# Weighing an expert's silu before the product with its up half: GpSimd and VectorE change places in a fused post-norm block

## The chip, the core and the metric

The kernel runs on one core of a Trainium2 chip. The metric is the device time of one execution in microseconds (us), the median of several runs. A core has engines that take their own instructions in order and meet through semaphores: TensorE (PE, with its weight loads as PEld), VectorE (DVE), ScalarE (ACT), GpSimd (POOL) and SyncE (SP), which issues the DMAs here.

## The reference, cut to what matters

Eight batches of 512 tokens by 128 channels pass an attention block, a layer norm, a mixture of experts and a second layer norm. The part that the change touches is the mixture of experts: one shared expert and 64 routed ones, of which each token has six.

```python
shared = silu(x @ sg_w.T) * (x @ su_w.T) @ sd_w.T
# comb: weight of each token for each expert, from a top-k router
h = silu(einsum('th,eih->eti', x, eg_w)) * einsum('th,eih->eti', x, eu_w)
routed = einsum('eti,ehi,te->th', h, ed_w, comb)
return (shared + routed).reshape(B, S, H)
```

All is in 32-bit floats. The kernel computes each product of matrices as three matmuls over a high and a low part of both operands.

## The kernel before, in words

The eight batches run one after the other; their mixture of experts sets the frame. A batch has NS = 33 steps, one for each unit of 128 hidden rows: step 0 is the shared expert, steps 1 to 32 hold two routed experts each. All tiles are 128 partitions by 512 tokens.

In a step, TensorE makes the gate half (three matmuls, `gate_up`, L341) and the up half (three more), each into a bank of PSUM. ScalarE takes silu of the gate half into `silu` (`gate_act`, L578). VectorE multiplies it by the up half from PSUM into `prod` (`product`, L873; instruction L887). GpSimd multiplies that by the token weights `comb` of the two experts into `hid` (`scale`, L794; L800, "the weighing"). ScalarE casts `hid` to its high part `hid_hi` (`hidden_hi`, L586; L592, "the cast"), VectorE subtracts to get the low part `hid_lo` (`hidden_lo`, L899; L901, "the rest"), and TensorE adds three matmuls of the down projection into `y_ps` (`down`, L362). Step 0 has no weighing: its product goes straight into `hid`. The last step of the last batch is weighed on VectorE (`scale_last`, L890). The buffers `silu`, `prod` and `hid` are three deep each (R = 3) and are parts of one tensor, `work`.

The order of each engine's queue is written by hand. In step s TensorE has gate(s), up(s), then down(s - 3) (LAG = 3); the last step of a batch has down(29) and down(30), and down(31) and down(32) come in the first two steps of the next batch. ScalarE has silu(s), then the cast of s - 1. VectorE has the product of s, then the rest of s - 1. GpSimd has the weighing of s. The gate and up banks are used in turn by two units, so gate(s) waits for silu(s - 2) and up(s) for the product of s - 2; steps 0 and 18 borrow banks of the attention part.

Between these, at places (step, AHEAD / AMID / BEHIND) that the tables PE_AT, ACT_AT, POOL_AT and DVE_AT (L257 to L287) give, the engines do the attention and the router of the next batch, and the second norm of the batch before: projections and key/value norms in steps 1 to 11 (the roots by iteration on VectorE, steps 5 to 8), rest of kn on GpSimd (10, BEHIND), attention in 13 to 16 (`add_x` on VectorE at (16, AMID), on which gate(18) waits), its feed-forward with gelu at 18, the layer norm in 22 to 26, the router in 28 to 32. The router's weights are turned by TensorE at (1, AMID) of the batch that uses them and copied to `comb` by ScalarE there (`take_weights`, L594); the weighing of step 1 waits for that copy. The last batch has no attention work beside it. Batches 1 to 6 run in a loop of two batches an iteration.

Of the kernel before, what the change touches and what calls it, by code (L numbers as in the profile page):

```python
# [6 lines left out]
def post_ln_block(  # L7
# [38 lines left out]
    NS = moe_w.shape[2] // P  # L46
# [3 lines left out]
    PIECES = [(0, 0), (1, 0), (0, 1), (1, 1), (0, 2), (2, 0), (2, 1), (2, 2), (1, 2)]  # L50
# [6 lines left out]
    R = 3  # L57
# [4 lines left out]
    with ctx:  # L62
# [12 lines left out]

        work = sb("work", [P, 3 * R, T])
        silu = [work[:, i, :] for i in range(R)]
        prod = [work[:, 2 * R + i, :] for i in range(R)]
        hid = [work[:, R + i, :] for i in range(R)]
        stage = [work[:, 3 * i:3 * i + 3, :].rearrange("p a t -> p (a t)")[:, 0:PC * P]  # L80
                 .rearrange("p (j h) -> p j h", h=P) for i in range(3)]
# [127 lines left out]
        def wait(eng, which, value):  # L209

            if not (isinstance(value, int) and value <= 0):
                eng.wait_ge(which, value)

        def chunks_done(b, step):

            return b * NS + (step + 1)
# [23 lines left out]
        def scaled_done(b, step):  # L240

            return b * (NS - 1) + step

        def halves(t):

# [330 lines left out]
        def _(act):  # L576

            def gate_act(b, side, first, step):  # L578
                act.wait_ge(s_gate, chunks_done(b, step))
                if first and step == 0:  # L580
                    act.wait_ge(s_wlo, len(PIECES) - 2)
                wait(act, s_prod, chunks_done(b, step - R))
                act.activation(silu[step % R], banks(side, step)[0][:, :], ACT.Silu)\  # L583
                    .then_inc(s_silu, 1)

            def hidden_hi(b, step):  # L586
                if step == 0:
                    act.wait_ge(s_prod, chunks_done(b, 0))
                else:
                    act.wait_ge(s_scaled, scaled_done(b, step))  # L590
                wait(act, s_down, chunks_done(b, step - R))
                act.copy(hid_hi[step % R][:, :], hid[step % R]).then_inc(s_hhi, 1)  # L592

# [199 lines left out]
        def _(pool):  # L793
            def scale(b, step):  # L794

                pool.wait_ge(s_prod, chunks_done(b, step))  # L796
                if step == 1:
                    pool.wait_ge(s["comb"], b + 1)
                wait(pool, s_hlo, chunks_done(b, step - R))
                pool.tensor_tensor(hid[step % R], prod[step % R], comb[:, :],  # L800
                                   ALU.mult).then_inc(s_scaled, 1)

            def rest(out, whole, hi, done):
# [18 lines left out]
            def rest_piece(k):  # L822
                m, part = PIECES[k]
                pool.wait_ge(s_whi, k + 1)
                wait(pool, s_wlo, k)
                rest(moe_lo[m][:, part * PC * P:(part + 1) * PC * P],
                     stage[k % 3].rearrange("p j h -> p (j h)"),
                     moe_hi[m][:, part * PC * P:(part + 1) * PC * P], s_wlo)
# [31 lines left out]
            rest_piece(6)  # L860
            rest_piece(7)
            rest_piece(8)
            batch(0, 0, True, False)
            with pool.Fori(1, NB - 1, 2) as b:
                batch(b, 1, False, False)
# [4 lines left out]
        @block.vector  # L870
        def _(dve):

            def product(b, side, first, step):  # L873

                dve.wait_ge(s_silu, chunks_done(b, step))
                dve.wait_ge(s_up, chunks_done(b, step))
                if step == 0:
                    wait(dve, s_hlo, chunks_done(b, -R))
                    if first:
                        dve.wait_ge(s_wlo, len(PIECES) - 1)  # L880
                else:
                    if first and step == 1:
                        dve.wait_ge(s_wlo, len(PIECES))

                    wait(dve, s_scaled, scaled_done(b, step - R) if step > R
                         else scaled_done(b - 1, NS - R + step % R))
                dve.tensor_tensor((hid if step == 0 else prod)[step % R], silu[step % R],  # L887
                                  banks(side, step)[1][:, :], ALU.mult).then_inc(s_prod, 1)

            def scale_last(b, step):  # L890

                dve.wait_ge(s_prod, chunks_done(b, step))
                dve.wait_ge(s["comb"], b + 1)
                dve.wait_ge(s_scaled, scaled_done(b, step - 1))
                wait(dve, s_hlo, chunks_done(b, step - R))
                dve.tensor_tensor(hid[step % R], prod[step % R], comb[:, :],
                                  ALU.mult).then_inc(s_scaled, 1)

            def hidden_lo(b, step):  # L899
# [275 lines left out]
            def batch(b, side, first, last):  # L1175
                for step in range(NS):
                    between(b, side, first, last, (step, AHEAD))
                    product(b, side, first, step)
                    if last and step == NS - 1:
                        scale_last(b, step)  # L1180
                    between(b, side, first, last, (step, AMID))
                    if step >= 1:
                        hidden_lo(b, step - 1)
                    elif not first:
                        hidden_lo(b - 1, NS - 1)
                    between(b, side, first, last, (step, BEHIND))
# [171 lines left out]
```

## Time and profile before

| what | value |
|---|---|
| time, median of 3 runs | 792.91 us (790.02 to 794.6) |
| span of the profiled execution | 785.3 us |
| PE busy | 696.3 us (89%) |
| DVE busy | 657.6 us (84%) |
| ACT busy | 428.3 us (55%) |
| POOL busy | 422.8 us (54%) |
| mean granted TensorE clock | 0.973 of full speed |

The span runs from the first to the last instruction of the profiled execution; the time of a run holds some us more around it. Busy time counts an instruction from start to end, time in which it is held by another engine included. Matmuls overlap, so their durations (0.39 us) are longer than their distance (0.23 us). A line of the timeline gives the start, the duration, engine and line of an instruction, what it writes and reads, and in brackets the idle time of the engine before it with what is taken to have ended it.

### The profile page before, as it was taken

To read this page: it belongs to the slowest core of one execution; us is meant where nothing else is said; L and a number is where in the kernel's file an instruction comes from. 1 tells how busy PE (TensorE), PEld (TensorE's weight loads), DVE (VectorE), ACT (ScalarE), POOL (GpSimd) and SP (SyncE) were. 2 spreads that over 40 slices of the span, in tenths; PEclk is the share of its full clock that TensorE was granted. 3 is DMA by queue.
4 is the path that set the end of the run, shared out by engine and by line. 5 is a ranking of instruction groups with operands and counts; after the bars stand their busy time and mean duration, and the time that the engine had idled before them with its cause. 6 is when DMAs were issued, how large, how long until landed. Compare 5 with 4: busy or idle time off the path is not lost.

```text
span 785.3 us, 11495 instructions
## 1 busy us (share of the span) xinstructions
PE 696.3 (89%) x3049; PEld 542.0 (69%) x3049; DVE 657.6 (84%) x1268; ACT 428.3 (55%) x867; POOL 422.8 (54%) x287
## 2 busy tenths in 40 slices
PE   7669889898998889897998989978898979989994
PEld 6557667676776667675776767756676857768873
DVE  6888987989888988879879898879888898787675
ACT  4335457454765457554664547544575546645653
POOL 4535556546554565536564556534656455646662
PEclk8987999999999999999999999999999999999998
DMA  6320000000010000000001000000000000000000
GB/s 220 103 70 1 0 15 0 1 1 1 1 28 2 0 2 1 28 2 0 1 0 28 0 0 1 27 3 0 0 0 27 1 0 1 0 15 0 1 5 23
DMA packets 7159, 11.90 MB, mean 15 GB/s; under 512 B 576, under 2 KB 4672, under 8 KB 7104
## 3 DMA queue, kind: packets, MB, share of 16 engines
q1 hardware_dynamic: 6816, 11.04, 4.4%
q10 hardware_dynamic: 288, 0.30, 0.2%
q14 instruction: 42, 0.34, 0.2%
q8 instruction: 13, 0.21, 0.1%
HBM read 9.25 MB, written 2.10 MB: 14 GB/s over the span
## 4 chain that ended last, share of the span: by engine, by line
issue 56%; POOL 22%; DVE 9%; PE 9%; ACT 2%; POOLq 1%; DMA 1%; DVEq 0%; ACTq 0%; SPq 0%
POOL work L800 21%; DVE work L887 1%; POOL kn L804 1%; DVE tmp L946 1%; PE y_ps L325 1%; DMA xt<-x_t_in 1%; ACT hid_hi L592 1%; POOLq L796 1%; PE y_ps L326 1%; DVE left L1100 1%; PE y_ps L327 1%; PE up_ps L327 1%; PE gate_ps L325 1%; PE gate_ps L326 0%; PE up_ps L325 0%
## 5 line engine op out<-in xcount | busy, mean ns | idle before, releaser
L800 POOL TENSOR_TENSOR work<-work,comb 128x512 f32<-128x512 f32 x255 | 377.7, 1491 | 314.2 <-DVE work L887 290.3
L901 DVE TENSOR_TENSOR hid_lo<-work,hid_hi 128x512 fp32r<-128x512 f32 x264 | 260.8, 988 | 65.6 <-ACT hid_hi L592 64.5
L592 ACT CAST hid_hi<-work 128x512 fp32r<-128x512 f32 x264 | 164.2, 622 | 221.3 <-POOL work L800 215.3
L887 DVE TENSOR_TENSOR work<-work,up_ps 128x512 f32<-128x512 f32 x248 | 168.7, 680 | 20.7 <-ACT work L583 6.4
L583 ACT ACTIVATE work<-gate_ps 128x512 f32<-128x512 f32 x248 | 147.9, 596 | 42.3 <-PE gate_ps L327 41.5
L325 PE MATMUL y_ps<-hid_hi,moe_hi 128*128 128x512 f32 x264 | 111.1, 421 | 49.4 <-ACT hid_hi L592 47.2
L325 PEld LDWEIGHTS y_ps<-hid_hi,moe_hi 128*128 128x128 f32 x264 | 49.9, 189 | 84.1 <-ACT hid_hi L592 67.5
L327 PE MATMUL y_ps<-hid_hi,moe_lo 128*128 128x512 f32 x264 | 105.2, 399 | 0.0
L326 PE MATMUL y_ps<-hid_lo,moe_hi 128*128 128x512 f32 x264 | 104.7, 397 | 0.0
L325 PE MATMUL up_ps<-xn_hi,moe_hi 128*128 128x512 f32 x248 | 100.2, 404 | 4.5 <-DVE work L887 4.3
L325 PE MATMUL gate_ps<-xn_hi,moe_hi 128*128 128x512 f32 x248 | 99.0, 399 | 0.0
L326 PE MATMUL gate_ps<-xn_lo,moe_hi 128*128 128x512 f32 x248 | 98.1, 395 | 0.0
L326 PE MATMUL up_ps<-xn_lo,moe_hi 128*128 128x512 f32 x248 | 97.7, 394 | 0.0
L327 PE MATMUL up_ps<-xn_hi,moe_lo 128*128 128x512 f32 x248 | 97.5, 393 | 0.0
L327 PE MATMUL gate_ps<-xn_hi,moe_lo 128*128 128x512 f32 x248 | 97.3, 393 | 0.0
L325 PEld LDWEIGHTS up_ps<-xn_hi,moe_hi 128*128 128x128 f32 x248 | 46.7, 188 | 24.6 <-DVE work L887 15.3
L327 PEld LDWEIGHTS y_ps<-hid_hi,moe_lo 128*128 128x128 f32 x264 | 50.2, 190 | 11.9
L325 PEld LDWEIGHTS gate_ps<-xn_hi,moe_hi 128*128 128x128 f32 x248 | 47.2, 190 | 10.4
L327 PEld LDWEIGHTS gate_ps<-xn_hi,moe_lo 128*128 128x128 f32 x248 | 46.8, 189 | 10.7
L327 PEld LDWEIGHTS up_ps<-xn_hi,moe_lo 128*128 128x128 f32 x248 | 46.7, 188 | 10.6
L326 PEld LDWEIGHTS y_ps<-hid_lo,moe_hi 128*128 128x128 f32 x264 | 50.3, 190 | 5.5
L326 PEld LDWEIGHTS gate_ps<-xn_lo,moe_hi 128*128 128x128 f32 x248 | 46.9, 189 | 10.2
(179 smaller groups left out, 905.4 us busy)
## 6 DMA issues: line engine op xcount, KB each, us to landing
work<-moe_w_in SPq DMA_DIRECT2D x9, 704.0 KB, 4.1
xt<-x_t_in SPq DMA_DIRECT2D x8, 256.0 KB, 2.7
out<-z_out SPq DMA_DIRECT2D x8, 256.0 KB, 2.3
shared<-proj_in SPq DMA_DIRECT2D x1, 352.0 KB, 3.2
row<-rows_in ACTq DMA_DIRECT2D x1, 288.0 KB, 5.6
col<-cols_in ACTq DMA_DIRECT2D x1, 7.0 KB, 3.4
```

The costliest lines, as they stand in the source:

```text
L325: pe.matmul(out, w_hi, m_hi, start=start, stop=False)
L326: pe.matmul(out, w_hi, m_lo, start=False, stop=False)
L327: return pe.matmul(out, w_lo, m_hi, start=False, stop=stop)
L583: act.activation(silu[step % R], banks(side, step)[0][:, :], ACT.Silu)\
L592: act.copy(hid_hi[step % R][:, :], hid[step % R]).then_inc(s_hhi, 1)
L796: pool.wait_ge(s_prod, chunks_done(b, step))
L800: pool.tensor_tensor(hid[step % R], prod[step % R], comb[:, :], ALU.mult).then_inc(s_scaled, 1)
L804: pool.tensor_tensor(out, whole, hi, ALU.subtract).then_inc(done, 1)
L887: dve.tensor_tensor((hid if step == 0 else prod)[step % R], silu[step % R], banks(side, step)[1][:, :], ALU.mult).then_inc(s_prod, 1)
L901: dve.tensor_tensor(hid_lo[step % R][:, :], hid[step % R], hid_hi[step % R][:, :], ALU.subtract).then_inc(s_hlo, 1)
L946: last = dve.scalar_tensor_tensor(r, y, -0.5, y, ALU.mult, ALU.mult)
L1100: last = dve.match_replace(left[:, t, :], top[:, t, :], masked[:, t, :], 0.0)
```

## The change

In each expert unit with a weighing, GpSimd multiplies the output of silu by the token weights into `weighed` (the buffers that were `prod`), and VectorE's product of that with the up half comes behind it and writes `hid`, which the cast reads. The waits follow: the weighing waits for silu in place of the product; the product waits for the weighing and the up half; the cast waits for the product in place of the weighing; silu's buffer is free when the weighing has read it, the buffer of the weighed silu when the product has read it, and `hid` when the rest has read it. Step 0 stays as it was. For the last unit VectorE does both, the weighing first.

```diff
-        prod = [work[:, 2 * R + i, :] for i in range(R)]
+        weighed = [work[:, 2 * R + i, :] for i in range(R)]
...
+        def scaled_before(b, step):
+
+            return scaled_done(b, step - R) if step > R else scaled_done(b - 1, NS + step - R)
...
-                wait(act, s_prod, chunks_done(b, step - R))
+                if step == R:
+                    act.wait_ge(s_prod, chunks_done(b, 0))
+                else:
+                    wait(act, s_scaled, scaled_before(b, step))
                 act.activation(silu[step % R], banks(side, step)[0][:, :], ACT.Silu)\
                     .then_inc(s_silu, 1)
 
             def hidden_hi(b, step):
-                if step == 0:
-                    act.wait_ge(s_prod, chunks_done(b, 0))
-                else:
-                    act.wait_ge(s_scaled, scaled_done(b, step))
+                act.wait_ge(s_prod, chunks_done(b, step))
...
-                pool.wait_ge(s_prod, chunks_done(b, step))
+                pool.wait_ge(s_silu, chunks_done(b, step))
                 if step == 1:
                     pool.wait_ge(s["comb"], b + 1)
-                wait(pool, s_hlo, chunks_done(b, step - R))
-                pool.tensor_tensor(hid[step % R], prod[step % R], comb[:, :],
+                wait(pool, s_prod, chunks_done(b, step - R))
+                pool.tensor_tensor(weighed[step % R], silu[step % R], comb[:, :],
                                    ALU.mult).then_inc(s_scaled, 1)
...
+            pool.wait_ge(s_wlo, len(PIECES))
             batch(0, 0, True, False)
...
-            def product(b, side, first, step):
-
-                dve.wait_ge(s_silu, chunks_done(b, step))
-                dve.wait_ge(s_up, chunks_done(b, step))
+            def product(b, side, first, last, step):
+
                 if step == 0:
-                    wait(dve, s_hlo, chunks_done(b, -R))
+                    dve.wait_ge(s_silu, chunks_done(b, 0))
                     if first:
                         dve.wait_ge(s_wlo, len(PIECES) - 1)
                 else:
-                    if first and step == 1:
-                        dve.wait_ge(s_wlo, len(PIECES))
-
-                    wait(dve, s_scaled, scaled_done(b, step - R) if step > R
-                         else scaled_done(b - 1, NS - R + step % R))
-                dve.tensor_tensor((hid if step == 0 else prod)[step % R], silu[step % R],
+                    if last and step == NS - 1:
+                        scale_last(b, step)
+                    dve.wait_ge(s_scaled, scaled_done(b, step))
+                dve.wait_ge(s_up, chunks_done(b, step))
+                wait(dve, s_hlo, chunks_done(b, step - R))
+                dve.tensor_tensor(hid[step % R], (silu if step == 0 else weighed)[step % R],
                                   banks(side, step)[1][:, :], ALU.mult).then_inc(s_prod, 1)
...
             def scale_last(b, step):
 
-                dve.wait_ge(s_prod, chunks_done(b, step))
+                dve.wait_ge(s_silu, chunks_done(b, step))
                 dve.wait_ge(s["comb"], b + 1)
                 dve.wait_ge(s_scaled, scaled_done(b, step - 1))
-                wait(dve, s_hlo, chunks_done(b, step - R))
-                dve.tensor_tensor(hid[step % R], prod[step % R], comb[:, :],
+                wait(dve, s_prod, chunks_done(b, step - R))
+                dve.tensor_tensor(weighed[step % R], silu[step % R], comb[:, :],
                                   ALU.mult).then_inc(s_scaled, 1)
...
-                    product(b, side, first, step)
-                    if last and step == NS - 1:
-                        scale_last(b, step)
+                    product(b, side, first, last, step)
```

## Rows read from the trace of the kernel before

**Rows 1.** Page, totals: busy us, share, instructions; and busy time by stretch.

```profile
span 785.3 us, 11495 instructions
PE 696.3 (89%) x3049; PEld 542.0 (69%) x3049; DVE 657.6 (84%) x1268; ACT 428.3 (55%) x867; POOL 422.8 (54%) x287
...
450.00:540.00 90.00, 81.41 (x360) 63.01 (x359) 75.85 (x149) 50.75 (x105) 47.81 (x33) 0.98 0.02 7
```

**Rows 2.** Groups by line: busy us, mean ns, idle before and its releaser.

```profile
L800 POOL TENSOR_TENSOR work<-work,comb 128x512 f32<-128x512 f32 x255 | 377.7, 1491 | 314.2 <-DVE work L887 290.3
L901 DVE TENSOR_TENSOR hid_lo<-work,hid_hi 128x512 fp32r<-128x512 f32 x264 | 260.8, 988 | 65.6 <-ACT hid_hi L592 64.5
```

**Rows 3.** Timeline, plain steps of the last batch.

```profile
716.07 0.39 PE L325 MATMUL gate_ps<-xn_hi,moe_hi 128*128 128x512 f32 x1
...
716.96 0.60 ACT L583 ACTIVATE work<-gate_ps 128x512 f32<-128x512 f32 x1 [0.51 <-DVE work L887]
...
717.02 2.95 POOL L800 TENSOR_TENSOR work<-work,comb 128x512 f32<-128x512 f32 x2 [1.23 <-DVE work L887]
...
718.14 0.39 PE L325 MATMUL gate_ps<-xn_hi,moe_hi 128*128 128x512 f32 x1
...
719.39 1.13 DVE L901 TENSOR_TENSOR hid_lo<-work,hid_hi 128x512 fp32r<-128x512 f32 x1 [1.00 <-ACT hid_hi L592]
...
720.45 0.67 DVE L887 TENSOR_TENSOR work<-work,up_ps 128x512 f32<-128x512 f32 x1
...
721.04 0.68 DVE L901 TENSOR_TENSOR hid_lo<-work,hid_hi 128x512 fp32r<-128x512 f32 x1
...
723.64 0.39 PE L325 MATMUL y_ps<-hid_hi,moe_hi 128*128 128x512 f32 x1
```

**Rows 4.** Timeline, a rest that TensorE waits for, in step 24.

```profile
403.46 0.68 DVE L901 TENSOR_TENSOR hid_lo<-work,hid_hi 128x512 fp32r<-128x512 f32 x1
...
404.28 0.47 PE L325 MATMUL y_ps<-hid_hi,moe_hi 128*128 128x512 f32 x1
...
405.05 0.39 PE L325 MATMUL gate_ps<-xn_hi,moe_hi 128*128 128x512 f32 x1
```

**Rows 5.** Timeline, root iterations: a held rest, the first and last of four TensorE waits.

```profile
356.64 1.80 DVE L901 TENSOR_TENSOR hid_lo<-work,hid_hi 128x512 fp32r<-128x512 f32 x1
...
358.59 0.48 PE L325 MATMUL y_ps<-hid_hi,moe_hi 128*128 128x512 f32 x1 [1.05 <-ACT hid_hi L592]
...
369.94 0.47 PE L325 MATMUL y_ps<-hid_hi,moe_hi 128*128 128x512 f32 x1 [1.05 <-ACT hid_hi L592]
```

**Rows 6.** Timeline, start of a batch, step 1.

```profile
431.44 0.69 DVE L887 TENSOR_TENSOR work<-work,up_ps 128x512 f32<-128x512 f32 x1 [0.20 <-ACT work L583]
...
431.79 0.59 ACT L597 COPY comb<-a_ps 128x512 f32<-128x512 f32 x1 [0.53 <-PE a_ps L467]
...
432.54 1.29 POOL L800 TENSOR_TENSOR work<-work,comb 128x512 f32<-128x512 f32 x1 [5.48 <-ACT comb L597]
...
433.12 0.69 DVE L913 TENSOR_TENSOR kv_room<-a_ps,row 128x512 f32<-128x512 f32 x1 [1.00 <-PE a_ps L382]
```

**Rows 7.** Timeline, silu and product of step 16, and gate of step 18.

```profile
382.60 0.64 ACT L583 ACTIVATE work<-gate_ps 128x512 f32<-128x512 f32 x1
...
383.59 0.67 DVE L887 TENSOR_TENSOR work<-work,up_ps 128x512 f32<-128x512 f32 x1
384.19 0.67 DVE L1021 TENSOR_TENSOR shared<-xt,a_ps 128x512 f32<-128x512 f32 x1
...
385.48 0.40 PE L325 MATMUL a_ps<-xn_hi,moe_hi 128*128 128x512 f32 x1
```

**Rows 8.** Timeline and stretches, end of a batch (the stretch's 0.57 is the granted clock).

```profile
423.56 1.55 DVE L901 TENSOR_TENSOR hid_lo<-work,hid_hi 128x512 fp32r<-128x512 f32 x1 [0.33 <-ACT hid_hi L592]
...
425.26 0.73 PE L325 MATMUL y_ps<-hid_hi,moe_hi 128*128 128x512 f32 x1 [2.40 <-ACT hid_hi L592]
...
425.00:429.00 4.00, 3.74 (x10) 2.99 (x11) 3.93 (x17) 1.49 (x4) 1.27 (x1) 0.57 0.01 4
```

## What the change will do to the time, predicted

> **What bounds the kernel now.** I read the page's busy totals first. TensorE is busy 696.3 of 785.3 us and VectorE 657.6 [rows 1], so one of the two is late nearly everywhere, and a share over the span cannot say which. The groups by line come next [rows 2]. The weighing on GpSimd has a mean of 1491 ns and the rest `hid_lo` on VectorE one of 988. Alone the weighing takes 1.29 us [rows 6] and `hid_lo` 0.68 us [rows 4]; the means are longer because one is held while the other runs. In [rows 3] a `hid_lo` that starts inside a pair of weighings (717.02 + 2.95 = 719.97) lasts 1.13 us and ends at 720.52, 0.55 us after the pair; the 1.80 us one of [rows 5] is of the same kind. The product reads one operand from PSUM and keeps its 0.67 us.
>
> Then I read the timeline at two kinds of place. In the last batch, which has no attention work beside it, TensorE starts a gate group every 2.07 us (716.07, 718.14), which is its nine matmuls at 0.23 us: there TensorE is the bound and nothing else costs [rows 3]. GpSimd runs its weighings in pairs, VectorE its two rests behind the pair. In the other batches a step takes 2.73 us on average: the 90 us stretch of [rows 1] holds 33 GpSimd instructions, which is one batch of 33 steps. There TensorE shows idle time ahead of `y_ps`: four times in the root iterations, from 358.59 to 369.94, 3.3 us in sum [rows 5], and 2.40 us at the batch's end, 425.26 [rows 8]. The releaser named is the cast, but by the order of the queues what is waited for is the `hid_lo` of the same unit, which ended just before (356.64 + 1.80 = 358.44). So in those stretches VectorE, with its inserted work and held by GpSimd, is late and TensorE waits for it. Behind the 2.40 us wait the granted clock is 0.57 over 4 us, that is, mostly the 1.2 GHz level, which costs 0.43 x 4 = 1.7 us.
>
> **The change, part by part.** No instruction is added or removed: 255 weighings stay on GpSimd, the eight unweighed products of step 0 and the very last unit's weighing stay on VectorE. What changes is who waits for whom. Before: silu, product, weighing, cast, rest. After: silu, weighing, product, cast, rest. The chain from silu to `hid_lo` has the same five durations. The DMAs and SP's queue are not touched; GpSimd's early wait for the split weights is for its own work, which is done by then: nothing.
>
> *What is taken out.* The weighing needs VectorE's product no more. Where VectorE is busy with other work, the weighing is done early and the cast follows the product at once instead of 1.29 us later.
>
> *What is put in.* VectorE takes its work in order. Its product could start as soon as silu and the up half were there, and up is only three matmuls behind gate, out (716.07 + 5 x 0.23 + 0.39 = 717.61) as silu ends (717.56) [rows 3]. Now it starts no sooner than 0.07 + 1.29 + 0.07 = 1.43 us after silu (a hand-over between engines takes 0.04 to 0.14: gate's end 716.92 to 716.96 [rows 3], 404.14 to 404.28 [rows 4]), and later by what a rest holds the weighing up (2.95 - 2 x 1.29 = 0.37 in that pair). Behind the product in VectorE's queue stand `hid_lo` of the unit before and all attention work of that step; TensorE waits for the product two units on (its up bank), ScalarE for its cast, and ScalarE's next silu stands behind that cast. So a wait of about 1.3 us is put ahead of every hand-over that goes through VectorE. It costs nothing where VectorE is later than that anyway, and all of it where another engine is waiting for that hand-over.
>
> The Trainium skill ("SBUF — State Buffer", Who interferes with whom) says that a VectorE instruction with two SBUF inputs and a GpSimd instruction that reads SBUF exclude each other for their whole length, whichever starts first, while one with a single SBUF input does not contend. The held rests and the undisturbed products agree. What this would make of the change by itself is the first rival below.
>
> *Plain steps (last batch).* I walk one unit from the end G of its gate group: 716.07 + 2 x 0.23 + 0.39 = 716.92 [rows 3]. Silu ends at G + 0.64, the weighing at G + 2.00; the product follows the rest of an earlier unit; the weighing two periods T later holds this unit's `hid_lo`, which ends at G + 2T + 2.00 + 0.55. TensorE wants it at G + 3T + 0.52 (723.64 is 6.72 behind G) and starts 0.14 behind the release [rows 4]. At T = 2.07 that is 6.69 + 0.14 against 6.73: 0.1 us late; today this unit's rest is done at 721.72, 1.9 us early. The loop closes over two units: `hid_lo`'s end 404.14 to the end of the next gate group (405.05 + 2 x 0.23 + 0.39 = 405.90) 1.76, silu 0.64, weighing 0.07 + 1.29, rest 0.55, together 4.31 us or 2.16 a unit. Some 27 plain steps by 0.09: +2.4 us. Bounds: 0, if the order on the port comes out better than in my walk, and 11, if each step were 0.4 longer (the serial order below).
>
> *Start of a batch.* The weighing of step 1 waits for `comb` (copied from 431.79 on, weighing at 432.54), while VectorE has started that product at 431.44 and goes on [rows 6]. After the change this product stands behind the weighing: 432.54 + 1.29 + 0.07 = 433.90, 2.5 us later. 1.0 us of it lies in time in which VectorE waits today for a projection (433.12). Left: 1.5 us, and the 1.43 us ahead of each later product keeps VectorE that late until its own work is the bound. Bounds: 0 to 2.5.
>
> *Root iterations and kn (steps 5 to 13).* In both orders VectorE and the shared port set the pace: a product, a rest, the iterations and a hold of about 1.1 us a step (1.80 - 0.68) [rows 5]. The weighing no longer waits for the product, but silu of unit s+2 stands in ScalarE's queue behind the cast of unit s, so the weighing again comes up as VectorE reaches its two-operand work. I take no gain, and +0.3 for the weighing of step 11, which stands behind GpSimd's rest of kn and now holds VectorE's product too. Bounds: -3.3 (the four TensorE waits vanish) to +1.5.
>
> *The attention chain (steps 14 to 27).* Here steps wait for hand-overs: `add_x` follows the product of step 16, and TensorE's gate group of step 18 waits for it [rows 7]. Silu of step 16 ends at 383.24, the product starts at 383.59, `add_x` at 384.19 (done 384.86), the gate group at 385.48 without a wait, with some 0.5 us to spare. With 1.43 in place of the 0.35, `add_x` comes 1.1 us later, and up to 2.4 if the batch's lateness adds to it. The same happens behind gelu (silu, product and up bank of the next units) and in the root of the LayerNorm. Three hand-overs at about 1.1, less what TensorE has to spare: +2.0, between 0 and +4.
>
> *End of a batch.* VectorE is the bound in the router's steps. `hid_lo` of step 30 waits 0.33 us for a cast that waits for GpSimd and is held for 1.55 - 0.68 = 0.87; TensorE waits 2.40 us for it [rows 8]. With the weighing done early both go: -1.2 us. The 1.7 us at the lower clock may go with it; I count that in the low bound alone.
>
> The sum: 1.5 + 0.3 + 2.0 - 1.2 = +2.6 us for each of the seven batches with attention work, 18.2, and 2.4 in the last: +20.6. The span 785.3 becomes 805.9; the runs' median of 792.91 stands 7.6 us above the profiled span, which is the time around it. **Forecast 813 us.**
>
> **The rivals.** *Faster: the port.* The weighing of unit s+1 runs beside the product of unit s, which it does not hold; `hid_lo` goes back from 988 towards 680 ns, and TensorE's 3.3 us of waits in steps 5 to 13 and the 1.2 at the end go in seven batches: 31 us, 762 us; at half that 777. For it: 0.31 us of the mean rest is hold [rows 2]. Against it: there are as many weighings as before, and ScalarE's queue paces them. The page on SBUF named above would put the gain here, since it lets the product through.
>
> *No change.* The 1.43 us fall into VectorE's idle time, 785.3 - 657.6 = 128 us [rows 1], and gain and loss cancel: 789 to 797 us. For it: the 1.9 us to spare in plain steps. Against it: the hand-overs of the attention chain have 0.5.
>
> *Much slower: the serial order.* If `hid_lo` gets the port ahead of the weighing each time, a step is hand-over, product, rest and weighing in a row, 0.07 + 0.60 + 0.60 + 1.29 = 2.56: 11 us more in the last batch where I have 2.4, and with the upper bounds of the attention and batch-start parts (+4.5 a batch) about 838. It decides from where a step lasts over 2.37 us, since then the next silu lets the weighing start (T - 1.29 behind the last one) only after the product's end (0.48 + 0.60 behind it).
>
> That the weighing would not move at all is excluded: it waits for nothing of its unit's product any more.
>
> **How the numbers follow.** Forecast 0.64 (798 to 828), no change 0.14, faster 0.15, much slower 0.07. The seven batches at +0.5 to +4.5 and the last at +2.4 give 799 to 827; taking in the case of no change, the range is 790 to 828. A measurement of this kernel can tell about 0.5%, 4 us, from no change: faster 0.15, same 0.13, slower 0.72.
>
> **What would show it.** Right: VectorE's product waits mostly for GpSimd, which it hardly does now; GpSimd waits for silu; gate groups in the last batch come every 2.1 to 2.2 us; the gate group of step 18 shows a wait; the wait at a batch's end is nearer 1 us. Wrong: mean `hid_lo` under 0.85 us, plain gate groups still at 2.07, or the four waits from 358 to 370 gone. The forecast fails most easily if the lateness at a batch's start is absorbed in the steps behind it, or if the lower clock goes in every batch.

## The result, and the profile after

The changed kernel takes 804.68 us (median of 5 runs, 803.31 to 808.07) against 792.91 us (789.86 to 795.13): a ratio of 1.017 with a 95% interval of 1.013 to 1.021. It is slower, by 11.8 us between the medians; the forecast was 813 us.

The page of the changed kernel: totals, then groups by line (busy us, mean ns, idle before and what ended most of it). The weighing is now L804, the product L890, the cast L596, the rest L904, silu L590.

```profile
span 806.3 us, 11303 instructions
PE 711.1 (88%) x3049; PEld 535.3 (66%) x3049; DVE 672.7 (83%) x1268; ACT 436.3 (54%) x867; POOL 390.4 (48%) x287
...
L804 POOL TENSOR_TENSOR work<-work,comb 128x512 f32<-128x512 f32 x255 | 348.1, 1368 | 362.6 <-ACT work L590 294.9
L904 DVE TENSOR_TENSOR hid_lo<-work,hid_hi 128x512 fp32r<-128x512 f32 x264 | 258.2, 978 | 3.7 <-ACT hid_hi L596 3.6
L890 DVE TENSOR_TENSOR work<-work,up_ps 128x512 f32<-128x512 f32 x248 | 168.6, 680 | 93.6 <-POOL work L804 90.4
...
L329 PE MATMUL y_ps<-hid_hi,moe_hi 128*128 128x512 f32 x264 | 115.5, 437 | 29.2 <-DVE hid_lo L904 25.6
L329 PE MATMUL up_ps<-xn_hi,moe_hi 128*128 128x512 f32 x248 | 102.3, 412 | 24.6 <-DVE work L890 24.6
```

Against [rows 2], VectorE's waiting has moved by one instruction: the rest waited 64.5 us for the cast and now 3.6; the product waited 3.4 us for the weighing (in the view below) and now 90.4. The sum of the two goes from 67.9 to 94.0. The rest itself is hardly shorter (978 ns, 988 in [rows 2]), so the hold between the two engines is still there. It has moved, though: counted in order, 33 rests a batch, the mean rest goes from 1.37 to 0.96 us in steps 5 to 13 of the first seven batches, from 0.85 to 0.96 in steps 14 to 27, and from 0.88 to 1.27 in the last batch.

The waits of the changed kernel (engine and line waited for: us in total, times, longest), first those that the change made longer:

```profile
POOL work L804 <- ACT work L590: 294.9, 205, 5.7
...
DVE work L890 <- POOL work L804: 90.4, 63, 3.9
...
PE y_ps L329 <- DVE hid_lo L904: 25.6, 36, 2.8
...
PE up_ps L329 <- DVE work L890: 24.6, 36, 1.2
...
ACT att_hi L654 <- DVE shared L1024: 18.0, 8, 2.6
```

The same view of the kernel before, its lines for the last three and for the product:

```profile
PE y_ps L325 <- ACT hid_hi L592: 47.2, 46, 2.4
...
PE up_ps L325 <- DVE work L887: 4.3, 7, 0.8
...
ACT att_hi L650 <- DVE shared L1021: 1.6, 1, 1.6
...
DVE work L887 <- POOL work L800: 3.4, 5, 0.7
```

TensorE waits 47.2 - 25.6 = 21.6 us less at the down projection and 24.6 - 4.3 = 20.3 more at the up bank, which comes free with the product. In the attention chain ScalarE waits 16.4 us more for `add_x`, whose output it casts in `att_hi`.

The timeline shows how. Step 16 of the changed kernel, the place that answers to [rows 7] (start, duration, instruction, idle before and its releaser):

```profile
483.42 0.65 ACT L590 ACTIVATE work<-gate_ps 128x512 f32<-128x512 f32 x1
...
484.15 1.29 POOL L804 TENSOR_TENSOR work<-work,comb 128x512 f32<-128x512 f32 x1 [1.24 <-ACT work L590]
484.18 1.81 DVE L904 TENSOR_TENSOR hid_lo<-work,hid_hi 128x512 fp32r<-128x512 f32 x1
...
485.92 0.67 DVE L890 TENSOR_TENSOR work<-work,up_ps 128x512 f32<-128x512 f32 x1
...
486.51 0.67 DVE L1024 TENSOR_TENSOR shared<-xt,a_ps 128x512 f32<-128x512 f32 x1
...
487.24 0.51 PE L329 MATMUL a_ps<-xn_hi,moe_hi 128*128 128x512 f32 x1 [0.17 <-DVE shared L1024]
```

Silu ends at 484.07 and the weighing starts at once. The rest that stands ahead of the product in VectorE's queue, that of step 14, starts 0.03 us behind the weighing, is held by it and lasts 1.81 us; the product of step 16 and `add_x` stand behind that rest. From silu's start to the product's it is 2.50 us, in [rows 7] 383.59 - 382.60 = 0.99 us. So the weighing delays the product in two ways, as what it waits for (until 485.44) and as what holds the instruction ahead of it; here the second lasts longer. Over the seven batches it is 2.5 to 3.0 us from silu to product in this step, where it was 1.0 to 1.1. The gate group of step 18, which had no wait, now starts behind `add_x`: 0.17 us late here and in two other batches, 1.20 to 1.23 in three.

In the last batch the gate groups of the changed kernel come in pairs (the timeline, to hold against [rows 3]):

```profile
735.79 0.40 PE L329 MATMUL gate_ps<-xn_hi,moe_hi 128*128 128x512 f32 x1
...
737.89 0.39 PE L329 MATMUL gate_ps<-xn_hi,moe_hi 128*128 128x512 f32 x1
...
740.13 0.40 PE L329 MATMUL gate_ps<-xn_hi,moe_hi 128*128 128x512 f32 x1
```

Two units take 740.13 - 735.79 = 4.34 us, one long and one short, against 2 x 2.07 = 4.14.

The lock between the engines follows a rule of the Trainium skill ("SBUF — State Buffer", Who interferes with whom): a VectorE instruction with two SBUF inputs contends with a GpSimd one that reads SBUF. The trace agrees: the rest takes 1.81 us here beside a weighing, while a product, with one operand in PSUM, took 0.69 us inside the pair of weighings of [rows 3] (717.70).

### The profile page after: what moved, and what is told of

It is laid out like the page before. It is cut to its first block, busy times and chain, and to the rows that moved or that the text cites. A ratio compares the mean times of both kernels' runs of the same rounds, so it can differ in the third digit from the quotient of the medians.

```text
span 806.3 us, 11303 instructions
## 1 busy us (share of the span) xinstructions
PE 711.1 (88%) x3049; PEld 535.3 (66%) x3049; DVE 672.7 (83%) x1268; ACT 436.3 (54%) x867; POOL 390.4 (48%) x287
## 4 chain that ended last, share of the span: by engine, by line
issue 52%; DVE 21%; POOL 14%; PE 10%; ACT 2%; POOLq 1%; DMA 1%; DVEq 0%; SPq 0%; ACTq 0%
POOL work L804 14%; DVE hid_lo L904 6%; DVE work L890 4%; DVE score L1056 1%; PE y_ps L329 1%; DVE tmp L949 1%; DVE tmp L951 1%; PE y_ps L331 1%; DVE group_left L1074 1%; DMA xt<-x_t_in 1%; PE y_ps L330 1%; DVE group_on L1078 1%; PE gate_ps L329 1%; PE gate_ps L331 1%; POOLq L800 1%
## 5 line engine op out<-in xcount | busy, mean ns | idle before, releaser
L804 POOL TENSOR_TENSOR work<-work,comb 128x512 f32<-128x512 f32 x255 | 348.1, 1368 | 362.6 <-ACT work L590 294.9
L904 DVE TENSOR_TENSOR hid_lo<-work,hid_hi 128x512 fp32r<-128x512 f32 x264 | 258.2, 978 | 3.7 <-ACT hid_hi L596 3.6
L890 DVE TENSOR_TENSOR work<-work,up_ps 128x512 f32<-128x512 f32 x248 | 168.6, 680 | 93.6 <-POOL work L804 90.4
L596 ACT CAST hid_hi<-work 128x512 fp32r<-128x512 f32 x264 | 164.8, 624 | 144.2 <-DVE work L890 139.4
L590 ACT ACTIVATE work<-gate_ps 128x512 f32<-128x512 f32 x248 | 148.6, 599 | 82.5 <-PE gate_ps L331 73.3
L329 PE MATMUL y_ps<-hid_hi,moe_hi 128*128 128x512 f32 x264 | 115.5, 437 | 29.2 <-DVE hid_lo L904 25.6
L329 PE MATMUL up_ps<-xn_hi,moe_hi 128*128 128x512 f32 x248 | 102.3, 412 | 24.6 <-DVE work L890 24.6
L330 PE MATMUL up_ps<-xn_lo,moe_hi 128*128 128x512 f32 x248 | 97.8, 395 | 0.0
L331 PEld LDWEIGHTS y_ps<-hid_hi,moe_lo 128*128 128x128 f32 x264 | 49.9, 189 | 11.8
```

Of the source, the lines that this page charges most:

```text
L329: pe.matmul(out, w_hi, m_hi, start=start, stop=False)
L330: pe.matmul(out, w_hi, m_lo, start=False, stop=False)
L331: return pe.matmul(out, w_lo, m_hi, start=False, stop=stop)
L804: pool.tensor_tensor(weighed[step % R], silu[step % R], comb[:, :], ALU.mult).then_inc(s_scaled, 1)
L890: dve.tensor_tensor(hid[step % R], (silu if step == 0 else weighed)[step % R], banks(side, step)[1][:, :], ALU.mult).then_inc(s_prod, 1)
L904: dve.tensor_tensor(hid_lo[step % R][:, :], hid[step % R], hid_hi[step % R][:, :], ALU.subtract).then_inc(s_hlo, 1)
```

## The experiments

Most of these kernels keep the changed order in some steps and take the order of before in others, by a table that each wait and each operand is chosen from. The core of that edit, here for `late_14_27`:

```diff
+    FIRST_WEIGHED = tuple(range(1, 14)) + tuple(range(28, 33))
...
-                pool.wait_ge(s_silu, chunks_done(b, step))
+                if early(last, step):
+                    pool.wait_ge(s_silu, chunks_done(b, step))
+                else:
+                    pool.wait_ge(s_prod, chunks_done(b, step))
...
+                else:
+                    wait(pool, s_hlo, chunks_done(b, step - R))
+                    pool.tensor_tensor(hid[step % R], weighed[step % R], comb[:, :],
+                                       ALU.mult).then_inc(s_scaled, 1)
```

Product, cast and silu choose in the same way. The ratios below are to the kernel before, run beside each on the same chip; the differences to the changed kernel are between medians, 804.7 us for the changed one, and good to some 3 us.

**The wait alone.** In `beside` the product reads silu's output itself, so it waits for no weighing. GpSimd still does every weighing, into a buffer that nobody reads; the token weights are thus left out of the output.

```diff
-                    dve.wait_ge(s_scaled, scaled_done(b, step))
+                    dve.wait_ge(s_silu, chunks_done(b, step))
...
-                dve.tensor_tensor(hid[step % R], (silu if step == 0 else weighed)[step % R],
+                dve.tensor_tensor(hid[step % R], silu[step % R],
```

> The weighing of each unit still runs on GpSimd right behind silu, with the same operands and the same hold of the shared port, but VectorE's product reads silu itself and no longer waits for it; the weighted silu is left unused, so the token weights are left out of the routed experts. Theory (the cost is the wait of 1.43 us that the changed kernel puts ahead of each product): that cost is gone, and with it every wait for GpSimd on the way to the down projection: 755 to 785 us, under the kernel before, and the rest on VectorE still lasts 0.9 to 1.0 us on average. Rival (the cost is the port, since the weighing starts earlier and holds VectorE's rests): the port is held as in the changed kernel, so 800 to 808 us.

Measured: 763.33 us, ratio 0.962 (0.955 to 0.969), 41 us under the changed kernel. Its groups by line (L816 the weighing, L916 the rest, L902 the product):

```profile
L816 POOL TENSOR_TENSOR work<-work,comb 128x512 f32<-128x512 f32 x255 | 352.4, 1387 | 298.5 <-ACT work L602 240.6
L916 DVE TENSOR_TENSOR hid_lo<-work,hid_hi 128x512 fp32r<-128x512 f32 x264 | 246.1, 932 | 28.0 <-ACT hid_hi L608 27.9
...
L902 DVE TENSOR_TENSOR work<-work,up_ps 128x512 f32<-128x512 f32 x248 | 168.5, 679 | 18.4 <-ACT work L602 17.1
```

The weighings are all there, take as long (1387 ns, 1368 in the changed kernel) and still hold the rests (932 ns). With the wait gone, 41 us go: what costs is that the product stands behind the weighing; that the two engines hold each other up does not cost this by itself. The 41 us are not the price of the change, for here nothing between silu and the down projection waits for the weighing any more, while in the order of before the cast does: against the kernel before, run beside it, `beside` saves 28 us. The port rival is out as an account of the whole: 0.31 us of hold in the mean rest would have had to go, and 0.01 went.

**Which steps.** Four kernels put the order of before back in one range of steps each, in all eight batches:

```diff
 late_1_4:   FIRST_WEIGHED = tuple(range(5, 33))
 late_5_13:  FIRST_WEIGHED = tuple(range(1, 5)) + tuple(range(14, 33))
 late_14_27: FIRST_WEIGHED = tuple(range(1, 14)) + tuple(range(28, 33))
 late_28_32: FIRST_WEIGHED = tuple(range(1, 28))
```

> Steps 1 to 4 of each batch in the order of before, all others in the changed order. The prediction's term for the start of a batch, 1.5 us in each of seven batches, would give 794 us. The traces show silu not falling back in these steps (-0.1 to -0.5 us from step 0 to 5), which would give 802 to 808 us: the lateness of VectorE at a batch's start is absorbed.

> Steps 5 to 13 of each batch (root iterations and kn) in the order of before, all others in the changed order. The prediction's term, +0.3 us a batch, would give 802 to 804 us. The traces show silu gaining 0.6 to 1.6 us between steps 5 and 11, so that the changed order helps there: 808 to 815 us.

> Steps 14 to 27 of each batch in the order of before (product, then weighing), all others in the changed order. Theory (the hand-overs of the attention chain and of the layer norm carry the cost; silu falls back by some 3 us between steps 11 and 30 of a batch in the two traces): 2 to 3 us less in each of seven batches, and 1 us in the last: 783 to 791 us. Rival 1 (the start of a batch, where the first weighing waits for the weights): no less than 800. Rival 2 (port): within 3 us of 804.7, since there are as many weighings and rests.

> Steps 28 to 32 of each batch (router) in the order of before, all others in the changed order. The prediction's term for a batch's end, -1.2 us in seven batches, says that undoing it costs 8 us: 810 to 815 us. If VectorE's own work of the router hides the whole difference, 802 to 808 us.

| steps in the order of before | median, us | ratio (95%) | to the changed kernel, us |
|---|---|---|---|
| 1 to 4 | 806.26 | 1.016 (1.008 to 1.023) | +1.6 |
| 5 to 13 | 812.38 | 1.024 (1.018 to 1.031) | +7.7 |
| 14 to 27 | 781.30 | 0.984 (0.978 to 0.991) | -23.4 |
| 28 to 32 | 809.21 | 1.026 (1.021 to 1.030) | +4.5 |

So the changed order costs 23.4 us in the attention chain and layer norm, and gives back 7.7 in the root iterations and 4.5, not much over the scatter, at the batch's end; at the start it is within the scatter of nothing. The four sum to 23.4 - 1.6 - 7.7 - 4.5 = 9.6 us, the whole change to 11.8. The clock does not explain the 23.4: the mean granted clock over the runs is 0.977 in both kernels.

The waits of `late_14_27` (product L917 where it is behind the weighing):

```profile
DVE work L917 <- POOL work L824: 48.8, 32, 4.3
...
PE up_ps L342 <- DVE work L917: 18.5, 23, 1.3
...
ACT att_hi L670 <- DVE shared L1066: 7.2, 6, 1.6
```

Nearly half of the product's 90.4 us of waits (41.6) and 10.8 of `att_hi`'s 18.0 lay in these steps. In `late_5_13` the opposite wait returns, TensorE again waits for units whose cast came late:

```profile
PE y_ps L342 <- ACT hid_hi L612: 25.0, 31, 1.1
```

The last batch of `late_14_27` shows both orders in one timeline: gate groups of steps that are weighed first, then of steps in the order of before.

```profile
714.63 0.40 PE L342 MATMUL gate_ps<-xn_hi,moe_hi 128*128 128x512 f32 x1
716.89 0.39 PE L342 MATMUL gate_ps<-xn_hi,moe_hi 128*128 128x512 f32 x1
718.98 0.40 PE L342 MATMUL gate_ps<-xn_hi,moe_hi 128*128 128x512 f32 x1
...
730.17 0.39 PE L342 MATMUL gate_ps<-xn_hi,moe_hi 128*128 128x512 f32 x1
732.24 0.39 PE L342 MATMUL gate_ps<-xn_hi,moe_hi 128*128 128x512 f32 x1
734.31 0.39 PE L342 MATMUL gate_ps<-xn_hi,moe_hi 128*128 128x512 f32 x1
```

Weighed first, two units take 718.98 - 714.63 = 4.35 us; in the order of before 734.31 - 730.17 = 4.14.

**Is the loss in one half of 14 to 27?**

```diff
 late_14_21: FIRST_WEIGHED = tuple(range(1, 14)) + tuple(range(22, 33))
 late_22_27: FIRST_WEIGHED = tuple(range(1, 22)) + tuple(range(28, 33))
```

> Steps 14 to 21 of each batch (attention, its feed-forward) in the order of before, all others in the changed order. With steps 14 to 27 so, the time fell by 23 us. The traces show silu falling back by 1.2 to 2 us between steps 11 and 20 and by another 2 from 20 to 26. If the hand-over of step 16 (product, then add_x, for which the gate group of step 18 waits) and that behind gelu carry it: 12 to 16 us less than the changed kernel, 789 to 793. If the layer norm carries it: over 797.

> Steps 22 to 27 of each batch (layer norm) in the order of before, all others in the changed order. If cost is in both groups as the traces say: 8 to 12 us less than the changed kernel, 793 to 797; if the attention steps carry all of it: within 3 us of 804.7. The two groups should add up to the 23 us of steps 14 to 27 if each hand-over costs by itself.

Measured: 789.39 us (0.997, 0.994 to 0.999) and 796.88 us (1.008, 1.004 to 1.011), that is 15.3 and 7.8 us under the changed kernel. Together 23.1, as much as both at once (23.4): the two losses add, and neither is the follow-on of the other. The `add_x` wait goes with the first half alone: `att_hi` waits 6.0 us in `late_14_21` and 18.9 in `late_22_27`.

**The best mix by these steps.** The changed order in steps 1 to 13 only, and nowhere in the last batch:

```diff
 early_1_13: FIRST_WEIGHED = tuple(range(1, 14))
             FIRST_WEIGHED_LAST = ()
```

> Steps 1 to 13 in the changed order, steps 14 to 32 and the whole last batch in the order of before. Theory (the changed order gains where VectorE is late by its own work, and costs where another engine waits for a hand-over): it keeps the gain of steps 5 to 13 and drops the cost of steps 14 to 27 and of the last batch's plain steps (2 us): 775 to 784 us, if the end of a batch gains nothing, and 783 to 792 if it gains what the prediction said. Faster than both kernels either way.

Measured: 781.80 us, ratio 0.990 (0.987 to 0.993): faster than both kernels, and by its median no better than `late_14_27`. Its mean granted clock is the lower one, 0.964 for 0.977.

**The loop.** The start of GpSimd's rest of kn marks every batch once. The first four of its seven starts in the changed kernel (timeline; the others are 468.59, 566.35 and 658.28):

```profile
97.21 1.20 POOL L808 TENSOR_TENSOR kn<-kv_room,kn 128x512 fp32r<-128x512 f32 x1 [0.70 <-ACT kn L646]
...
186.15 1.20 POOL L808 TENSOR_TENSOR kn<-kv_room,kn 128x512 fp32r<-128x512 f32 x1 [0.69 <-ACT kn L646]
...
278.10 1.20 POOL L808 TENSOR_TENSOR kn<-kv_room,kn 128x512 fp32r<-128x512 f32 x1 [0.68 <-ACT kn L646]
...
376.63 1.20 POOL L808 TENSOR_TENSOR kn<-kv_room,kn 128x512 fp32r<-128x512 f32 x1 [0.70 <-ACT kn L646]
```

Four of the six distances are 88.9 to 92.0 us, two are 98.5 and 97.8: those that hold a turn of the loop over batches (in the kernel before 88.9 to 90.6, and 92.9 and 92.8). In each the timeline shows TensorE or VectorE idle with nothing that the profile could name; the first turn, and the stretch around it (clock 0.64):

```profile
339.79 0.40 PE L331 MATMUL y_ps<-hid_hi,moe_lo 128*128 128x512 f32 x1
...
344.63 0.77 PE L329 MATMUL a_ps<-xn_hi,moe_hi 128*128 128x512 f32 x1 [4.45 <-issue]
...
340.00:348.00 8.00, 3.55 (x9) 2.72 (x9) 2.70 (x12) 1.72 (x3) 0.00 (x0) 0.64 0.04 9
```

Two kernels have the six batches of the loop written out one after the other, in either order:

```diff
-            with pool.Fori(1, NB - 1, 2) as b:
+            for b in range(1, NB - 1, 2):
 after_unrolled:  FIRST_WEIGHED = tuple(range(1, 33))
 before_unrolled: FIRST_WEIGHED = ()
```

> The changed kernel with the loop over batches 1 to 6 written out. In the traces the two turns of the loop cost the changed kernel some 5 us each against 1.4 to 2.3 us for the other batch borders. If that surplus is the way back to the loop's start (each engine fetching instructions again), it goes here: 6 to 8 us less than 804.7, so 795 to 799 us, and the gap to the kernel before in the same form is 9 to 14 us. If it belongs to the changed order, nothing changes: 801 to 808.

> The kernel before with the same loop written out. VectorE shows 2.7 us without work at each of the two turns there: 786 to 791 us if these are on the path, 789 to 794 if not.

Measured: 790.63 us (ratio 1.000, 0.997 to 1.003) and 775.27 us (0.982, 0.978 to 0.987). Each gains, 14.1 and, beside its own runs of the kernel before, 16.5 us, and both come out under every time that was expected. The distance between the two orders is 15.4 us, so the slowdown is there without the loop too. From batch to batch it is now 91.0 us in the changed order and 88.9 in the old one, five distances each within 0.2: the change costs 2.1 us a batch with attention.

**The mix without the loop.**

```diff
 mixed_unrolled: FIRST_WEIGHED = tuple(range(1, 14)) + tuple(range(28, 33))
                 FIRST_WEIGHED_LAST = ()
```

> Steps 14 to 27 and the whole last batch in the order of before, steps 1 to 13 and 28 to 32 in the changed order, and the loop over batches 1 to 6 written out. The loop costs the kernel before 16 us and the changed one 14; the mixed order is 10 us under the kernel before. If the two add up: 763 to 768 us, under both kernels and under the kernel before without its loop (775). If the mixed order's gain is in the turns of the loop: 772 to 776.

Measured: 775.04 us (0.978, 0.974 to 0.983). That is `before_unrolled` again, not 10 us under it; the last five distances are 88.4 to 89.0 us, as in the old order. The clock is a part of the answer. The end of two batches of the kernel before, by stretch (the number behind the fifth engine is the granted clock; two more, from 332 and 516 us on, have the same 0.79):

```profile
424.00:432.00 8.00, 6.74 (x25) 5.46 (x26) 7.39 (x21) 3.07 (x7) 1.84 (x2) 0.79 0.01 2
...
608.00:616.00 8.00, 7.31 (x29) 5.98 (x29) 6.87 (x21) 3.63 (x7) 1.33 (x2) 0.79 0.01 2
```

Four of its seven batch ends lose 0.21 x 8 = 1.7 us to the 1.2 GHz level behind TensorE's wait of 2.4 us [rows 8]. Its batches that have this and no turn last 90.6 us, those of `before_unrolled` 88.9: the difference is that 1.7. For in `before_unrolled` six of the seven ends, after waits of 2.29 us, keep the full clock, as here:

```profile
422.00:430.00 8.00, 6.93 (x34) 5.59 (x35) 7.12 (x22) 4.39 (x8) 2.38 (x2) 1.00 0.01 2
```

In the mix TensorE's waits at the same place are these (timeline of `mixed_unrolled`):

```profile
417.31 0.50 PE L342 MATMUL up_ps<-xn_hi,moe_hi 128*128 128x512 f32 x1 [1.27 <-DVE work L917]
...
420.45 0.47 PE L342 MATMUL y_ps<-hid_hi,moe_hi 128*128 128x512 f32 x1 [1.46 <-DVE hid_lo L946]
```

and those of `before_unrolled`:

```profile
418.67 0.51 PE L342 MATMUL up_ps<-xn_hi,moe_hi 128*128 128x512 f32 x1 [0.45 <-DVE work L922]
...
422.62 0.47 PE L342 MATMUL y_ps<-hid_hi,moe_hi 128*128 128x512 f32 x1 [2.29 <-ACT hid_hi L612]
```

1.27 + 1.46 = 2.73 us against 0.45 + 2.29 = 2.74: at full clock the changed order of steps 28 to 32 does not shorten the wait in this mix, it divides it. But the clock falls at no batch's end behind the divided one. In the looped form that takes back four times 1.7 us at the batch ends; in the written-out form there is next to nothing to take back. The looped mix loses a part of it again at its two turns, where the clock falls behind idle times without a releaser, 4.28 us of TensorE (337.13) and 2.47 of VectorE (521.13). Over the runs the mean granted clock is 0.977 in `late_14_27` and 0.970 in the kernel before beside it. By an estimate from these that is 0.007 x 790 = 5.5 of the 9.5 us between the means of the two; the other 4 stay open. They do not come from the turns, since the two distances that hold one are 95.2 and 92.9 us in this mix, 92.9 and 92.8 in the kernel before.

**The other mix without the loop.** The last run asks whether the gain of steps 1 to 13 is there at full clock, with the batch's end in the order of before:

```diff
 early_1_13_unrolled: FIRST_WEIGHED = tuple(range(1, 14))
                      FIRST_WEIGHED_LAST = ()
```

> The changed order in steps 1 to 13 only, the last batch in the order of before, the six batches of the loop written out. In the looped form this mix had batches of 86.8 and 87.9 us where the clock stayed up (88.9 and 89.7 in the kernel before) and 88.8 to 89.5 where it fell behind a 2.4 us wait at the batch's end. If the changed order really gains in the root iterations at full clock, and the clock mostly holds as it does in the written-out kernel before, batches come every 86.8 to 87.9 us, one to two less than there, six times over: 763 to 769 us. If the clock falls behind the waits at the batch ends in this form too, batches take 88.6 to 89.5 and the time is 774 to 778. If the gain is only what the looped form loses at its turns and clock, batches take 88.9 at full clock: 773 to 777.

Measured: 772.07 us (770.07 to 774.72), ratio 0.974 (0.969 to 0.979), the lowest of all kernels that compute the whole, and between the two ranges that were expected. The distances from batch to batch are 86.8 and 87.9 us as long as the clock holds, then 88.7, 88.1, 88.8 and 88.2. From the third on the clock falls behind the wait at the batch's end, which is 2.27 to 2.29 us as in `before_unrolled`:

```profile
326.00:334.00 8.00, 5.71 (x19) 4.27 (x18) 7.22 (x24) 3.36 (x6) 3.34 (x3) 0.79 0.00 0
415.00:423.00 8.00, 5.85 (x19) 4.62 (x20) 7.26 (x21) 3.84 (x7) 2.55 (x2) 0.79 0.00 0
504.00:512.00 8.00, 6.14 (x21) 4.91 (x22) 7.12 (x20) 3.63 (x7) 2.45 (x2) 0.79 0.00 0
```

The first steps' gain is thus real, one to two microseconds a batch, and the clock at the batch's end takes most of it, at five ends of seven. With the changed order in steps 28 to 32 as well the clock holds, but the batches are longer at full clock (87.3 and 88.9 us for 86.8 and 87.9); why, with waits at the batch's end of the same sum, stays open.

## Why the prediction was right in direction and too high

**What held.** The mechanism and the sign: the product waits for GpSimd (90.4 us, 3.4 before), GpSimd for silu, and `beside` shows that waiting for the weighing, with the weighings all in place, is what takes the time. In plain steps two units take 4.34 us (4.31 forecast, 4.14 before): the loop over two units closes as worked out. The gate group of step 18 has a wait in six batches, and the wait for the rest at a batch's end is 1.47 to 1.49 us where it was 2.40 to 2.43 (1.02 for 2.27 in the first batch).

**What missed.** Each step of the sum, per batch with attention. The measured value is the difference of the kernel with that range put back, less 0.1 us for each of its steps in the last batch, over seven:

| step of the prediction | forecast, us | bounds | measured, us |
|---|---|---|---|
| start of a batch (1 to 4) | +1.5 | 0 to 2.5 | (-1.6 - 0.4) / 7 = -0.3 |
| root iterations and kn (5 to 13) | +0.3 | -3.3 to 1.5 | (-7.7 - 0.9) / 7 = -1.2 |
| attention chain, layer norm (14 to 27) | +2.0 | 0 to 4 | (23.4 - 1.4) / 7 = +3.1 |
| end of a batch (28 to 32) | -1.2 | -2.9 with the clock | (-4.5 - 0.4) / 7 = -0.7 |
| sum | +2.6 | | +0.9 |

In the written-out form the whole is +2.1 a batch. The terms there were not taken apart. Two terms were too high and two too low, so the errors of the sum cancel in part, and that it has the right sign and size owes something to luck.

The sum also left the clock out, which the prediction counted in the low bound alone. The mean granted clock is 0.977 in the changed kernel and 0.966 to 0.971 in the kernel before beside the experiments, some 0.008 x 790 = 6 us by an estimate. At one clock the change would thus cost some 18 us in the looped form, and in the written-out form, with 0.982 and 0.979, 15.4 + 2.4, which is again some 18. That is near the 20.6 forecast: by this estimate much of the distance from the forecast to the result is the clock.

*Start of a batch.* The step that failed is "the 1.43 us ahead of each later product keeps VectorE that late until its own work is the bound". The delay of the first product is there: VectorE waits 2.35 us for the weighing of step 1 (445.19), behind `comb`. But the next product starts at 447.49 without a wait, the two behind it wait 0.75 us each, and TensorE, three units behind with its down projection, has no wait before 459.65. Lateness of VectorE was carried forward in the sum although nobody was waiting for it. The prediction named this as where it would fail most easily.

*Root iterations.* That "the weighing again comes up as VectorE reaches its two-operand work", and no gain with it, failed. In the changed kernel the rests at 456.49, 459.72, 462.19 and 465.13 last 0.68 us, unheld, where [rows 5] has 1.80. TensorE's waits in these steps of that batch (timeline; one of 0.24 us at 468.59 is left out):

```profile
459.65 0.50 PE L329 MATMUL up_ps<-xn_hi,moe_hi 128*128 128x512 f32 x1 [0.71 <-DVE work L890]
465.06 0.50 PE L329 MATMUL up_ps<-xn_hi,moe_hi 128*128 128x512 f32 x1 [0.42 <-DVE work L890]
472.16 0.47 PE L329 MATMUL y_ps<-hid_hi,moe_hi 128*128 128x512 f32 x1 [1.25 <-DVE hid_lo L904]
```

They sum to 2.6 us. In the kernel before there were four for `y_ps` in the same steps of that batch (1.05, 0.41, 0.78 and 1.05 us from 449.16 on), 3.3 in sum, and one of 0.99 for kn in step 13 (463.81) that is gone as well. So three of the four waits that the prediction had named as a sign against itself are gone, and the last is not. This is the port rival's mechanism. It is true of these steps only and worth 1.2 us a batch, a third of the 3.3 in the low bound.

*Attention chain.* Right in kind and too small: 3.1 for 2.0. The hand-over of step 16 was put at 1.1 to 2.4 us later. It is 1.5 us longer (2.50 for 0.99), because the rest ahead of the product is held as well. TensorE also waits at the up bank of steps 21 and 26, 0.71 and 0.74 us in that batch, where it had no wait.

*End of a batch.* "With the weighing done early both go: -1.2 us" was wrong in kind. The wait for the rest fell by 0.9 us, but a wait for the product ahead of it, at the up bank, grew: together 1.16 + 1.47 = 2.63 us in the changed kernel, 0.80 + 2.42 = 3.22 in the one before at the end of the same batch. Nor is that due to the order of these steps: in `late_28_32`, which has the order of before in them alone, one wait of 2.28 us is left, no more than the two together in the changed kernel (2.38 to 2.65), and between the written-out mix and `before_unrolled` there is no difference. What the changed order gives here is the clock: the 1.7 us that stood in the low bound alone were lost four times in the profiled execution of before and directly behind no such wait of the changed kernel. In `late_28_32` the clock falls at two ends more, which at 1.7 us each would be 3.4 of its 4.5 us.

*The time around the span* was taken as 7.6 us, the median less the profiled span. It is 1.7 to 1.8 us: the profiled execution of the changed kernel took 808.07 us with a span of 806.3, another run 804.68 with 802.9. The profiled execution of before, 785.3 by its span, thus took some 787 us, under the 789.86 to 795.13 of its timed runs. So 785.3 + 20.6 lies near the later span of 806.3 by chance: that execution is the slowest of five, and the medians rose by 11.8.

**The other rivals.** No change fell with the attention chain, as argued. The serial order (2.56 us a step) did not come: the pairs of weighings and rests keep 2.17.

**What stays open.** Why a turn of the loop costs the changed order some 6 us (98.5 and 97.8 against 92.0) and the old one some 2 (92.9 and 92.8 against 90.6) was not tried. The profile shows TensorE and VectorE without work and without a releaser, and a lower clock behind; what they wait for there is not in it.

## What to carry to other kernels

Moving an operation of a slow engine ahead of another engine's in a chain leaves the chain as long as it was, but puts the slow latency into the in-order queue of the second engine, ahead of all else that stands there. It gains where that queue is late by its own work, since the slow operation is then done early, and loses where others wait for hand-overs out of that queue, so choose the order by stage: here mixes of both orders beat either one, by 1 to 2% in the looped kernel against the better one. And look at the clock behind each wait before an order is credited with a gain: a wait of 2.3 us at a batch's end cost it in some forms and not in others, and the mix that gained 10 to 12 us in the loop gained nothing without it.

## What the runs showed of the hardware that was not expected

Writing out a loop of three iterations saved 14 to 16 us of some 800. At its first turn in the changed kernel TensorE stood idle for 4.45 us without a releaser in the profile, and the granted clock was 0.64 over the 8 us around it.

TensorE's clock fell behind four of the seven waits at a batch's end in the kernel before (all but one of them 2.40 to 2.43 us), and directly behind none of those of 1.47 to 1.49 in the changed one, though a second wait of 0.9 to 1.2 us stands 3 us ahead of them; there it fell at the two turns of the loop, behind the longer idle times. At 2.27 to 2.29 us it fell once in `before_unrolled` and five times in `early_1_13_unrolled`. A wait of one and the same length thus costs 1.7 us more in one kernel than in another, and the length of the wait alone does not tell which.
